# A vision tower of 128 images on one core: local outputs transposed right behind their addition, and the instruction orders of four engines written anew

## The chip, the cores and the metric

The kernel runs on one NeuronCore of a Trainium2 chip. A core has five engines that run side by side, each through its own queue in program order, and that meet at semaphores: TensorE (PE; its weight loads are shown apart as PEld), VectorE (DVE), ScalarE (ACT), GpSimd (POOL) and SyncE (SP), which here only starts transfers. The metric is the time of one execution on the device in microseconds (us), the median of several.

## What is computed

128 images of 3 x 84 x 84 go through four stages, the width being C = 256 throughout:

```
pe   = conv(x, conv_w, 14x14 patches)           # 36 patches per image, in 4 windows of 3 x 3
red  = mean of a window's 9 patches             # 4 rows per image
q    = ln(red) @ la_wq ; k, v = ln(pe) @ la_wkv # attention of each window's mean over its 9 patches, 8 heads
local_out = red + agg @ la_proj_w + la_proj_b   # "lo": one row per window
gk, gv = ln(local_out) @ ga_wkv                 # one class query attends over the 4 windows
patch_out = local_out @ mod_w + mod_b           # tokens 1 to 4
cls_out = cls + gagg @ ga_proj_w + ga_proj_b    # token 5; token 0 is a constant row
h += attention(ln(h))                           # causal, 16 heads, over the 6 tokens
h += (round(ln(h)/s) clipped) @ (ternary - 1) + bias
h += gated linear attention(ln(h))              # a state that decays from token to token
h += expert[floor(ln(h) . wr) mod 8](ln(h))     # 8 experts, 256 -> 1024 -> 256
```

Every token attends to earlier tokens only, so token t can be worked off as soon as window t-1 is done. patch_out needs local_out itself; only gk and gv need its normalised form.

## The kernel before

The 128 images lie on the 128 partitions, one image each. Every engine's work up to the experts is a list of named steps, `kind.index`, written out by hand in the table ORDER; the engine runs down its list, and a step begins with waits on the semaphores of what it needs. TensorE takes one step after the other, so a step whose wait isn't met holds up all that stand behind it.

The steps by name, where they matter here:
- For patch p: XT turns the pixels, CA and CB are the two halves of the convolution into the bank pConv, HT turns the normalised patch, KV multiplies it by la_wkv into the bank pKV (ACT copies it out in KE). DVE's BS and XH normalise the patch; POOL's CP, RA, RM and RS copy pixels, add up the window's mean and take reciprocal roots.
- For window w: W0 to W2 make the query from the mean; L0 and L1 are its scores against the first six and the last three patches, L2 the shift, L3 the softmax and the weighing of the values, L4 their sum (for the last window, TensorE adds them up itself while it turns them: W3.3). W3 turns the result, W4 multiplies it by la_proj, and DVE's step W4 adds the mean: that is `lo`. W5 turns lo, W6 multiplies it by mod_w (then DVE adds mod_b: token w+1, semaphore h_ready), W7 multiplies the normalised lo by ga_wkv.
- X0 to X2 are the attention of the class row over the windows, which gives token 5.
- For token t: S1 and S2 are its query, key and value, A1 to A3 its softmax attention, S3 and S4 the output projection, S5 and S6 the ternary product, S7 and S8a to S8d the products of the gated layer, G1 its scores, G3a the decay of the state, G3b its weighing, G2 a normalisation, S10 and S11 the last product; S11b ends with the token's row, and DVE's last S11b starts the routing to the experts.
- E0 to E2 work off token 0's expert row ahead of the others.
- F.n are n filler products of 128 columns on TensorE into a bank that nobody reads.

In each token's and window's chain a normalisation goes through two engines: DVE takes moments (two instructions), POOL adds epsilon and takes the power -0.5 (two instructions), DVE or ACT applies it.

What W5 is before, on TensorE and on ACT: one step that waits for the normalised row (`lohat`), turns lo and the normalised row into two halves of the bank pHT, and signals once; ACT copies the first half, scales the second, and signals `loT_ready` once, for W6 and W7 alike:

```
pe.wait_ge(s["lohat"], i + 1)
claim("pHT")
turn(lo[:, :], pHT)
turn(xh_w, pHT, C).then_inc(s["loT_T"], 1)
hand("pHT", "loT_ready", i + 1)
```

`claim` waits until the last reader of a bank is done, `hand` names the next reader. DVE's step W4 is the addition and, behind it in the same step, the moments of lo.

Behind the listed steps come the routing (DVE, some TensorE), the scatter of the token rows, and twelve tiles of 128 rows through their experts, whose weights SP loads.

Of the kernel before, what the change touches and what calls it, by code (L numbers as in the profile page):

```python
# [96 lines left out]
HE.20 KE.19 CE.25 HE.21 KE.20 S8c.0 S8d.0 S3.1 W3.1 S9a.0 S9b.0 KE.21 HE.22 CE.26 S8b.0 HE.23 KE.22 XE.27 W5.1 KE.23 XE.28 S7.1 HE.24 S8a.1 W7.1 W1.2
S8c.1 S8d.1 W2.2 S9b.1 S9a.1 S8b.1 KE.24 HE.25 S10.0 XE.29 CE.27 KE.25 HE.26 KE.26 CE.28 S10.1 HE.27 XE.30 L3.2 KE.27 S1.2 CE.29 XE.31 CE.30 XE.32
W3.2 CE.31 XE.33 HE.28 XE.34 CE.32 KE.28 W5.2 CE.33 XE.35 HE.29 E0.0 CE.34 W7.2 S1.3 HE.30 KE.29 KE.30 HE.31 CE.35 S3.2 KE.31 HE.32 E1.0 KE.32 W1.3
S3.3 W2.3 HE.33 E1.1 E1.2 KE.33 HE.34 E1.3 KE.34 HE.35 KE.35 S7.2 S7.3 L3.3 S8a.2 S8b.2 S8d.2 S9b.2 S8b.3 S8a.3 S8c.2 S8d.3 S9b.3 S8c.3 S9a.2 S9a.3  # L100
# [4 lines left out]
RA.6 RS.6 CP.11 RA.7 RS.7 CP.12 RA.8 RM.0 RS.8 W0.0 CP.13 W2.0 RA.9 RS.9 CP.14 RA.10 RS.10 CP.15 RA.11 RS.11 CP.16 CP.17 RA.12 RS.12 RA.13 CP.18 RA.14
RS.13 CP.19 RS.14 RA.15 CP.20 W4.0 RS.15 CP.21 S4b.0 RA.16 RS.16 S4a.0 RA.17 CP.22 RM.1 RS.17 W0.1 S1a.1 RA.18 S1b.1 W2.1 RS.18 S6.0 CP.23 RA.19 CP.24
RS.19 RA.20 CP.25 RS.20 RA.21 RS.21 CP.26 RA.22 RS.22 CP.27 RA.23 RS.23 CP.28 RA.24 RA.25 RS.24 RS.25 G3b.0 S4a.1 S4b.1 RS.26 W4.1 RA.26 RM.2 CP.29
W0.2 S6.1 W2.2 CP.30 G2.0 CP.31 S1b.2 G3b.1 RA.27 RS.27 G2.1 S11.0 S1a.2 RA.28 CP.32 RS.28 S11.1 RA.29 CP.33 RA.30 CP.34 CP.35 RS.29 RS.30 RA.31 W4.2
# [7 lines left out]
CB.15 W4.0 S3.0 XT.18 CA.16 KV.12 CB.16 W5.0 S4.0 XT.19 Z5.0 W7.0 CA.17 HT.13 CB.17 HT.14 S5.0 C2.0 XT.20 CA.18 W6.0 CB.18 S6.0 S1.1 KV.13 S2b.1 CA.19
S2a.1 W1.1 XT.21 CB.19 W2.1 HT.15 S7.0 XT.22 KV.14 CA.20 S8a.0 CB.20 HT.16 KV.15 CA.21 XT.23 CB.21 HT.17 KV.16 CA.22 XT.24 HT.18 CB.22 KV.17 XT.25
CA.23 HT.19 CB.23 KV.18 CA.24 XT.26 HT.20 CB.24 KV.19 CA.25 S8c.0 CB.25 HT.21 KV.20 CA.26 S8d.0 S3.1 W3.1 KV.21 S4.1 HT.22 CB.26 W4.1 HT.23 S8b.0
KV.22 S5.1 XT.27 W5.1 S6.1 KV.23 XT.28 S7.1 HT.24 W6.1 XT.29 S8a.1 W7.1 S8c.1 W1.2 S8d.1 W2.2 S8b.1 HT.25 KV.24 S10.0 CA.27 CB.27 KV.25 HT.26 S11.0
# [1505 lines left out]
```

## Time and profile before

| | |
|---|---|
| median of 3 runs | 463.06 us (462.93 to 463.27) |
| the profiled execution's own time | 461.32 us |
| its span, first to last instruction | 459.5 us |
| PE busy | 438.6 us, 95% |
| DVE busy | 279.4 us, 61% |
| POOL busy | 182.6 us, 40% |
| ACT busy | 154.4 us, 34% |
| share of PE in the chain that ended last | 72% (DVE 14%, POOL 6%) |
| granted TensorE clock, mean | 0.995 |

The profile is of one execution; 1.8 us of its time lie outside the span. Start times in rows are us from the span's first instruction. TensorE's fp32 products go through the array twice, so a step of two products shows as four matmuls. The filler products count as PE busy like any other.

### The profile page before, as it was taken

How to read it: one execution, taken by the hardware profiler on the slowest of the kernel's cores; microseconds unless marked ns; L12 is line 12 of the kernel's file. 1: busy time of each engine (PE TensorE's matmuls, PEld its weight loads, DVE VectorE, ACT ScalarE, POOL GpSimd, SP SyncE). 2: the span in 40 equal slices, each digit the busy share in tenths (PEclk: the TensorE clock that was granted, in tenths of full speed). 3: DMA queues.
4: the chain of work that ended last, by engine and by line, in shares of the span. 5: the costliest groups of instructions: out<-in, count | busy, mean ns of one | idle time of the engine just before them, and what ended most of it. 6: DMA issues, size and time to landing. Idle time of an engine off the chain costs nothing.

```text
span 459.5 us, 7349 instructions
## 1 busy us (share of the span) xinstructions
PE 438.6 (95%) x2391; PEld 340.1 (74%) x2391; DVE 279.4 (61%) x641; ACT 154.4 (34%) x412; POOL 182.6 (40%) x304
## 2 busy tenths in 40 slices
...
GB/s 321 364 260 232 163 276 175 104 1 0 3 1 0 1 1 1 1 91 123 1 9 176 5 21 0 1 2 0 1 0 1 288 103 347 377 367 367 369 335 13
DMA packets 36143, 56.28 MB, mean 122 GB/s; under 512 B 4559, under 2 KB 27311, under 8 KB 36112
## 3 DMA queue, kind: packets, MB, share of 16 engines
...
q8 instruction: 17, 0.28, 0.3%
q14 instruction: 14, 0.11, 0.1%
...
## 4 chain that ended last, share of the span: by engine, by line
PE 72%; DVE 14%; POOL 6%; issue 3%; DMA 3%; ACT 1%; SPq 0%; POOLq 0%; DVEq 0%; ACTq 0%
PE pConv L901 16%; PE pKV L823 15%; PE pM L823 9%; PE pM L1169 9%; PE pXm L887 3%; PE pHT L829 2%; DMA sorted_rows<-pay,sloti 2%; PE pConv L1157 2%; PE pXl L1157 2%; PE pHT L1157 2%; PE pXm L1157 2%; POOL vd L777 2%; DVE att L1218 2%; PE pXm L860 2%; DVE prod L1217 2%
## 5 line engine op out<-in xcount | busy, mean ns | idle before, releaser
L901 PE MATMUL pConv<-cwT,xTm 128*128 128x256 f32 x288 | 73.9, 381 | 0.8 <-ACT vecT L555 0.7
L823 PE MATMUL pKV<-la_wkv,xhT 128*128 128x512 f32 x144 | 67.8, 593 | 0.0
L901 PEld LDWEIGHTS pConv<-cwT,xTm 128*128 128x128 f32 x288 | 50.8, 190 | 13.5 <-issue 8.5
L1169 PE MATMUL pM<-arena,kv 128*128 128x256 f32 x192 | 44.5, 386 | 0.0
L811 POOL DMA_INDIRECT out<-kv x12 | 11.7, 974 | 81.1 <-DVE kv L1578 81.1
L941 PEld LDWEIGHTS pXm<-w_qkv,cst 128*128 128x128 f32 x352 | 41.6, 192 | 2.2 <-issue 2.0
L941 PE MATMUL pXm<-w_qkv,cst 128*128 128x128 f32 x352 | 43.1, 276 | 0.0
L716 POOL TENSOR_TENSOR red_sum<-red_sum,pe_sb 128x256 f32<-128x256 f32 x32 | 27.1, 846 | 38.9 <-ACT pe_sb L533 38.4
L823 PEld LDWEIGHTS pKV<-la_wkv,xhT 128*128 128x128 f32 x144 | 26.0, 190 | 19.5 <-issue 18.2
L1169 PEld LDWEIGHTS pM<-arena,kv 128*128 128x128 f32 x192 | 36.4, 195 | 4.7
L539 ACT ACTIVATE xhT<-pHT,vecT 128x128 f32<-128x128 f32 x72 | 29.2, 458 | 24.6 <-PE pKV L823 12.7
L705 POOL COPY xp<-arena 128x588 f32<-128x588 f32 x36 | 26.2, 729 | 21.6 <-PE pXl L887 15.2
L659 ACT ACTIVATE kv<-pXl,kv 128x128 f32<-128x128 f32 x24 | 7.5, 365 | 77.0 <-PE pXl L1157 77.0
L1271 DVE BATCH_NORM_STATS2 bnp<-pe_sb 128x6 f32<-128x256 f32 x36 | 15.1, 419 | 28.8 <-ACT pe_sb L533 28.6
L552 ACT COPY kv<-pKV 128x512 f32<-128x512 f32 x36 | 21.1, 585 | 30.1 <-PE pKV L823 30.1
L524 ACT COPY xTm<-pXm 128x512 f32<-128x512 f32 x36 | 21.2, 590 | 29.5 <-PE pConv L901 22.6
L1568 DVE TENSOR_SCALAR kv<-pXm,kv 128x128 f32<-128x128 f32 x24 | 7.3, 346 | 36.9 <-PE pXm L1157 36.9
L1276 DVE TENSOR_SCALAR pe_sb<-pe_sb,mvp,rsp 128x256 f32<-128x256 f32 x36 | 17.8, 494 | 17.4 <-POOL rsp L692 17.1
L611 ACT COPY xT<-pT 128x256 f32<-128x256 f32 x24 | 9.0, 376 | 50.4 <-PE pT L836 25.2
L692 POOL TENSOR_TENSOR rsp<-rsp,mhalf 128x1 f32<-128x1 f32 x36 | 22.3, 619 | 3.0
L887 PEld LDWEIGHTS pXm<-cst,xp 128*128 128x128 f32 x144 | 17.7, 141 | 5.8 <-issue 3.7
L887 PE MATMUL pXm<-cst,xp 128*128 128x128 f32 x144 | 21.6, 273 | 0.0
...
## 6 DMA issues: line engine op xcount, KB each, us to landing
...
arena<-in_x SPq DMA_DIRECT2D x6, 1764.0 KB, 11.7
...
```

The costliest lines, as they stand in the source:

```text
L524: a.copy(xTm[:, i % 2, :], pXm[0:P, :]).then_inc(s["xm_ready"], 1)
L539: ins = a.activation(xhT[:, k, :], pHT[:, k * P:(k + 1) * P], ACT.Identity, scale=vecT[:, 4 + k:5 + k], bias=vecT[:, 6 + k:7 + k])
L552: a.copy(kv[:, i % KVRING, :], pKV[:, :]).then_inc(s["kv_ready"], 1)
L692: return g.tensor_tensor(dst, dst, mhalf[:, 0:dst.shape[1]], ALU.pow)
L705: g.tensor_copy(xp[:, i % 2, :].rearrange("p (r w) -> p r w", w=PS), strip[:, b, :, col:col + PS]).then_inc(s["xp_ready"], 1)
L716: g.tensor_tensor(red_sum[:, :], red_sum[:, :], src, ALU.add).then_inc(s["red_added"], 1)
L823: ins = pe.matmul(dst, lhs(k), w[:, k, n0:n1], start=(k == 0), stop=(k == KC - 1))
L887: ins = pe.transpose(dst, xp[:, i % 2, c * P:c * P + k], ident)
L901: ins = pe.matmul(pConv[:, 0:C], l, cwT[0:k, c, :], start=(c == 0), stop=(c == NCH - 1))
L941: pe.matmul(pXm[:, 0:P], ident, w_qkv[:, 0, 0:P], start=True, stop=True)
L1157: ins = pe.matmul(hid[pair][:, (c % 2) * P:(c % 2 + 1) * P], w1b[b][:, k, c * P:(c + 1) * P], xsT[b][:, k * P:(k + 1) * P], start=(k == 0) ...
L1169: ins = pe.matmul(yb[b][:, 0:C], hT[:, c, :], w2b[b][:, c, :], start=(c == 0), stop=(c == FC - 1))
```

## The change

Three things change:
- TensorE's and ACT's step W5 becomes two. W5a turns lo as soon as DVE's addition has signalled `lo_ready`, and ACT copies it and signals; W5b turns the normalised row when `lohat` is there, into the same first half of the bank, and ACT scales it and signals again. `loT_T` and `loT_ready` now count two for a window: W6 waits for the odd count, W7 for the even one.
- DVE's step W4 keeps the addition alone; the moments of lo are a step W4b of their own, which the order may place later.
- The four orders are written anew, fillers included: 176 filler products before, 152 now. No instruction is added or taken away but those fillers.

The code of it:

```diff
@@ -585,11 +586,13 @@
                 elif kind == "W3":
                     a.wait_ge(s["aggT_T"], i + 1)
                     a.copy(xT_w[:, 0:C], pHT[:, 0:C]).then_inc(s["aggT_ready"], 1)
-                elif kind == "W5":
-                    a.wait_ge(s["loT_T"], i + 1)
-                    a.copy(xT_w[:, 0:C], pHT[:, 0:C])
+                elif kind == "W5a":
+                    a.wait_ge(s["loT_T"], 2 * i + 1)
+                    a.copy(xT_w[:, 0:C], pHT[:, 0:C]).then_inc(s["loT_ready"], 1)
+                elif kind == "W5b":
+                    a.wait_ge(s["loT_T"], 2 * i + 2)
                     for k in range(KC):
-                        ins = a.activation(xT_w[:, C + k * P:C + (k + 1) * P], pHT[:, C + k * P:C + (k + 1) * P],
+                        ins = a.activation(xT_w[:, C + k * P:C + (k + 1) * P], pHT[:, k * P:(k + 1) * P],
                                            ACT.Identity, scale=vecT[:, 12 + k:13 + k], bias=vecT[:, 14 + k:15 + k])
                     ins.then_inc(s["loT_ready"], 1)
                 elif kind == "W7":
@@ -1015,19 +1018,23 @@
                     claim("pKV")
                     product(pKV[:, 0:C], lhs_w, la_proj, 0, C).then_inc(s["proj_done"], 1)
                     hand("pKV", "lo_ready", i + 1)
-                elif kind == "W5":
+                elif kind == "W5a":
+                    pe.wait_ge(s["lo_ready"], i + 1)
+                    claim("pHT")
+                    turn(lo[:, :], pHT).then_inc(s["loT_T"], 1)
+                    hand("pHT", "loT_ready", 2 * i + 1)
+                elif kind == "W5b":
                     pe.wait_ge(s["lohat"], i + 1)
                     claim("pHT")
-                    turn(lo[:, :], pHT)
-                    turn(xh_w, pHT, C).then_inc(s["loT_T"], 1)
-                    hand("pHT", "loT_ready", i + 1)
+                    turn(xh_w, pHT).then_inc(s["loT_T"], 1)
+                    hand("pHT", "loT_ready", 2 * i + 2)
                 elif kind == "W6":
-                    pe.wait_ge(s["loT_ready"], i + 1)
+                    pe.wait_ge(s["loT_ready"], 2 * i + 1)
                     claim("pKV")
                     product(pKV[:, 0:C], lhs_w, mod_w, 0, C).then_inc(s["patch_done"], 1)
                     hand("pKV", "h_ready", i + 1)
                 elif kind == "W7":
-                    pe.wait_ge(s["loT_ready"], i + 1)
+                    pe.wait_ge(s["loT_ready"], 2 * i + 2)
                     claim("pKV")
                     product(pKV[:, :], lambda k: xT_w[:, C + k * P:C + (k + 1) * P], ga_wkv, 0, 2 * C).then_inc(s["gkv_done"], 1)
                     hand("pKV", "gkv_ready", i + 1)
@@ -1314,7 +1321,7 @@
                 elif kind == "W1":
                     v.wait_ge(s["redrs"], i + 1)
                     if i:
-                        v.wait_ge(s["loT_T"], i)
+                        v.wait_ge(s["loT_T"], 2 * i)
                     v.tensor_scalar(xh_w, red[:, :], mv_["red"][:, i, 0:1], rs_["red"][:, i:i + 1], ALU.subtract, ALU.mult).then_inc(s["redhat"], 1)
                 elif kind in ("L0", "L1"):
 
@@ -1339,17 +1346,17 @@
                 elif kind == "L4":
                     w0 = (i % 2) * NPW
                     if i:
-                        v.wait_ge(s["loT_T"], i)
+                        v.wait_ge(s["loT_T"], 2 * i)
                     fold(agg[:, :], NPW, kv[:, w0:w0 + NPW, C:2 * C]).then_inc(s["agg_ready"], 1)
                 elif kind == "W4":
                     v.wait_ge(s["proj_done"], i + 1)
                     v.wait_ge(s["redT_T"], i + 1)
                     v.wait_ge(s["redb_ready"], i + 1)
                     v.tensor_tensor(lo[:, :], pKV[:, 0:C], red[:, :], ALU.add).then_inc(s["lo_ready"], 1)
+                elif kind == "W4b":
                     v.wait_ge(s["lo_ready"], i + 1)
                     moments("lo", i, [lo[:, :]], "lostat")
                 elif kind == "W5":
-                    v.wait_ge(s["redT_T"], i + 1)
                     v.wait_ge(s["lors"], i + 1)
                     v.tensor_scalar(xh_w, lo[:, :], mv_["lo"][:, i, 0:1], rs_["lo"][:, i:i + 1], ALU.subtract, ALU.mult).then_inc(s["lohat"], 1)
                 elif kind == "W6":
```

Of the table of orders, one line of DVE's before and the line that holds the same window's steps now:

```diff
-L0.3 S4a.3 S5.2 S6.2 S4b.3 S5.3 S6.3 L1.3 E2.0 L2.3 L3.3 S8.2 G1.2 G1.3 S8.3 G1b.2 G1b.3 G3a.2 G3b.2 W4.3 G3a.3 W5.3 G3b.3 G2a.2 G2a.3 G2b.2 X0a.0
+G3b.3 W4.3 G2a.3 W4b.3 G2b.3 W5.3 W6.3 S1.4 S11a.3 X0a.0 S2a.4 X0b.0 A1.4 S2b.4 X2.0 A2.4 S1.5 A3.4 S2a.5 S2b.5 A1.5 S4a.4 A2.5 S4b.4 A3.5 S5.4 S11b.3
```

What the new orders do is seen in three places.

**TensorE around the last patch.** First before: the row `pKV<-la_wkv,xhT` is KV.35, the last patch's product. Behind it stand token 0's expert rows (`pConv<-arena,kv`, E2), and the gated layer's products of tokens 2 and 3, in this order: S7 (`pT<-cst,pay`), S8d (`w_vg`), S8a (`w_gk`, 16 x 128), S8b (`w_qk`), S8c (128 x 256, from `hb`).

```order
L823 MATMUL pKV<-la_wkv,xhT 128x512 x2
L935 MATMUL pConv<-arena,kv 128x256 x2
L829 MATMUL pT<-cst,pay 128x128 x2
...
L829 MATMUL pT<-cst,pay 128x128 x2
L823 MATMUL pM<-w_vg,xT 128x512 x2
L1099 MATMUL pT<-xT,w_gk 16x128 x2
L823 MATMUL pM<-w_qk,xT 128x512 x2
L1108 MATMUL pT<-w_gk,hb 128x256
...
L823 MATMUL pM<-w_qk,xT 128x512 x2
...
L823 MATMUL pM<-w_vg,xT 128x512 x2
```

And the same place now:

```order
L826 MATMUL pKV<-la_wkv,xhT 128x512 x2
L938 MATMUL pConv<-arena,kv 128x256 x2
L832 MATMUL pT<-cst,pay 128x128 x2
L938 MATMUL pConv<-arena,kv 128x256 x2
L1106 MATMUL pT<-xT,w_gk 16x128 x2
L938 MATMUL pConv<-arena,kv 128x256 x2
L1115 MATMUL pT<-w_gk,hb 128x256
L938 MATMUL pConv<-arena,kv 128x256 x2
L826 MATMUL pM<-w_qk,xT 128x512 x2
L826 MATMUL pM<-w_vg,xT 128x512 x2
```

Token 2's products of the gated layer have gone ahead of KV.35 (two of 512 columns are left behind it where there were four), and two of the four E2 steps have come from ahead of it to behind it.

**TensorE from the last window's turn to its token.** The row `pHT<-cst,kv` is W3.3, `la_proj` W4.3, `pHT<-cst,agg` the turn of lo, `pHT<-cst,pay` that of the normalised lo, `ga_wkv` W7.3, `mod_w` W6.3, and `pXm<-w_qkv,cst` are fillers. Before:

```order
L836 MATMUL pHT<-cst,kv 128x128 x18
...
L823 MATMUL pKV<-la_proj,k 128x256 x2
L941 MATMUL pXm<-w_qkv,cst 128x128 x14
L829 MATMUL pHT<-cst,agg 128x128 x2
L829 MATMUL pHT<-cst,pay 128x128 x2
L941 MATMUL pXm<-w_qkv,cst 128x128 x6
L823 MATMUL pKV<-ga_wkv,k 128x512 x2
...
L823 MATMUL pKV<-mod_w,k 128x256 x2
```

Now:

```order
L839 MATMUL pHT<-cst,kv 128x128 x18
...
L826 MATMUL pKV<-la_proj,k 128x256 x2
L944 MATMUL pXm<-w_qkv,cst 128x128 x5
L832 MATMUL pHT<-cst,agg 128x128 x2
...
L826 MATMUL pKV<-mod_w,k 128x256 x2
...
L832 MATMUL pT<-cst,xh 128x128 x2
L832 MATMUL pHT<-cst,pay 128x128 x2
L832 MATMUL pT<-cst,pay 128x128 x2
L826 MATMUL pM<-w_out,xT 128x256 x2
L826 MATMUL pKV<-ga_wkv,k 128x512 x2
```

W6.3 has come from behind W7.3 to right behind the turn of lo; the turn of the normalised row has gone behind it, and S1.4 (`pT<-cst,pay`), the first step of token 4, stands ahead of W7.3.

**DVE from the last window's weighing to the addition.** The row `kv<-kv,att 128x9x256` is the end of L3.3, `agg<-pKV,red` the addition in W4.3. Before:

```order
L1259 TENSOR_TENSOR kv<-kv,att 128x9x256
L1447 SCALAR_TENSOR_TENSOR xh<-pT,rs_h,bc_bgk 128x256
L1449 SCALAR_TENSOR_TENSOR o<-xh 128x256
L1217 TENSOR_TENSOR prod<-k,q 128x768
L1218 TENSOR_REDUCE att<-prod 128x48
L1217 TENSOR_TENSOR prod<-k,q 128x1024
...
L1457 SCALAR_TENSOR_TENSOR xh<-xh,o 128x256 x2
L1462 TENSOR_TENSOR vd<-vd,xh 128x512
L1259 TENSOR_TENSOR prod<-vd,att 128x768
L1266 TENSOR_REDUCE o<-prod 128x256
L1348 TENSOR_TENSOR agg<-pKV,red 128x256
```

And now, as far as W6.3 (`pay<-pKV,bc_mod_b`):

```order
L1266 TENSOR_TENSOR kv<-kv,att 128x9x256
...
L1464 SCALAR_TENSOR_TENSOR xh<-xh,o 128x256
L1224 TENSOR_TENSOR prod<-k,q 128x1024
L1225 TENSOR_REDUCE att<-prod 128x64
L1469 TENSOR_TENSOR vd<-vd,xh 128x768
L1266 TENSOR_TENSOR prod<-vd,att 128x1024
L1273 TENSOR_REDUCE o<-prod 128x256
L1355 TENSOR_TENSOR agg<-pKV,red 128x256
L1215 BN_STATS bn_y<-o 128x6
...
L1215 BN_STATS bn_lo<-agg 128x6
...
L1361 TENSOR_SCALAR pay<-agg,mv_lo,rs_lo 128x256
L1364 TENSOR_TENSOR pay<-pKV,bc_mod_b 128x256
```

Gone from between are token 2's scores (128x768), its decay (128x512), weighing and sum; token 3's decay, weighing and sum have come from behind the addition to ahead of it. The moments of lo (`bn_lo`) no longer stand right behind the addition, and the class row's scores (`gkv<-gkv,gq`), which stood ahead of W6.3, have gone behind it.

## Rows read from the trace of the kernel before

**Rows 1.** Busy time of each engine by stretch: us, instructions, clock, DMA, GB/s.
```profile
12.00:246.00 234.00, 232.05 (x1059) 164.69 (x1060) 158.14 (x362) 110.65 (x294) 125.47 (x223) 1.00 0.32 92
246.00:287.00 41.00, 37.54 (x208) 27.05 (x206) 35.59 (x66) 14.23 (x37) 13.44 (x24) 1.00 0.11 33
287.00:350.00 63.00, 59.00 (x399) 48.47 (x400) 50.53 (x97) 10.86 (x29) 24.18 (x31) 1.00 0.00 1
```

**Rows 2.** Timeline of PE: start, us, line, tile, shape, count [idle before, releaser].
```profile
230.38 0.44 PE L829 MATMUL pHT<-cst,pay 128*128 128x128 f32 x2 [0.79 <-DVE pay L1318]
```

**Rows 3.** Chain that ended last: start, us, engine, tile, line, count; 244 to 320.
```profile
244.09 1.72 PE pKV L823 x4
...
249.69 0.54 PE pT L1099 x4
...
319.12 0.62 PE pT L1108 x2
```

**Rows 4.** Timeline of DVE, 246 to 272.
```profile
246.59 0.96 DVE L1217 TENSOR_TENSOR kv<-kv,pay 128x768 f32<-128x768 f32 x1 [1.30 <-ACT kv L552]
...
249.78 0.28 DVE L1252 TENSOR_REDUCE asum<-att 128x8 f32<-128x72 f32 x1 [0.33 <-ACT att L584]
...
253.08 0.48 DVE L1447 SCALAR_TENSOR_TENSOR xh<-pT,rs_h,bc_bgk 128x256 f32<-128x256 f32 x1
...
258.09 1.22 DVE L1218 TENSOR_REDUCE att<-prod 128x64 f32<-128x1024 f32 x1
...
265.53 0.42 DVE L1348 TENSOR_TENSOR agg<-pKV,red 128x256 f32<-128x256 f32 x1
...
266.55 0.94 DVE L1462 TENSOR_TENSOR vd<-vd,xh 128x768 f32<-128x768 f32 x1
268.36 0.41 DVE L1354 TENSOR_SCALAR pay<-agg,mv_lo,rs_lo 128x256 f32<-128x256 f32 x1 [0.86 <-POOL rs_lo L692]
268.69 1.22 DVE L1259 TENSOR_TENSOR prod<-vd,att 128x1024 f32<-128x1024 f32 x1
269.94 1.95 DVE L1266 TENSOR_REDUCE o<-prod 128x256 f32<-128x1024 f32 x1
```

**Rows 5.** Timeline of PE, 258 to 270.
```profile
258.47 4.29 PE L836 MATMUL pHT<-cst,kv 128*128 128x128 f32 x36
...
263.21 1.13 PE L823 MATMUL pKV<-la_proj,k 128*128 128x256 f32 x4 [0.24 <-ACT k L587]
...
268.83 0.44 PE L829 MATMUL pHT<-cst,agg 128*128 128x128 f32 x2 [1.36 <-DVE pay L1354]
```

**Rows 6.** Timeline of DVE, 274 to 288.
```profile
274.05 1.22 DVE L1217 TENSOR_TENSOR gkv<-gkv,gq 128x1024 f32<-128x1024 f32 x1
...
279.66 0.42 DVE L1357 TENSOR_TENSOR pay<-pKV,bc_mod_b 128x256 f32<-128x256 f32 x1
...
287.40 1.49 DVE L1217 TENSOR_TENSOR prod<-k,q 128x1280 f32<-128x1280 f32 x1
```

**Rows 7.** Chain that ended last, 332 to 350.
```profile
332.55 4.38 POOL vd L777
...
349.50 0.43 DVE pay L1492
```

**Rows 8.** Timeline, 300 to 328: two weighings of one shape, and a POOL product.
```profile
300.13 1.49 DVE L1259 TENSOR_TENSOR arena<-v,att 128x1280 f32<-128x1280 f32 x1
...
326.97 2.02 DVE L1259 TENSOR_TENSOR prod<-vd,att 128x1280 f32<-128x1280 f32 x1
...
327.72 1.85 POOL L783 TENSOR_TENSOR pay<-hb,bc_gamma 128x256 f32<-128x256 f32 x1
```

**Rows 9.** A window of 1 us, columns as in rows 1; granted clock third from last.
```profile
376.00:377.00 1.00, 0.27 (x2) 0.28 (x3) 0.00 (x0) 0.00 (x0) 0.00 (x0) 0.52 0.16 55
```

**Rows 10.** Chain that ended last, two expert tiles of the same work.
```profile
377.42 4.52 PE pM L1169 x16
...
385.73 3.46 PE pM L1169 x16
```

More of the change, by code:

```diff
@@ L97 @@
[L97 to L100, printed above, removed]
@@ L102 @@
+HE.31 E0.0 CE.34 W5b.2 KE.31 HE.32 W7.2 CE.35 KE.32 S3.3 HE.33 E1.0 W1.3 S10.2 KE.33 HE.34 W2.3 E1.1 KE.34 HE.35 E1.2 E1.3 KE.35 S7.3 S8a.3 L3.3 S8c.3
+S8b.3 S8d.3 S9a.3 S9b.3 W3.3 W5a.3 S10.3 W5b.3 S1.4 W7.3 X0.0 X1.0 S1.5 S3.4 S3.5 S7.4 S8a.4 S8d.4 S8c.4 S8b.4 S9a.4 S9b.4 S7.5 S8a.5 S8d.5 S8c.5
+S8b.5 S9a.5 S10.4 S9b.5 S10.5
 """,
     "pool": """
-T2.0 CP.0 CP.1 CP.2 RA.0 CP.3 RS.0 CP.4 RA.1 CP.5 RS.1 CP.6 RA.2 S1b.0 RS.2 CP.7 T1.0 RA.3 RS.3 CP.8 RA.4 RS.4 CP.9 RA.5 S1a.0 RS.5 CP.10 C1.0 C2.0
@@ L105 @@
[L105 to L108, printed above, removed]
@@ L116 @@
[L116 to L119, printed above, removed]
@@ new lines @@
+XT.15 CB.13 HT.12 KV.11 S8b.0 CA.14 XT.16 CB.14 KV.12 CA.15 W3.0 CB.15 W4.0 CA.16 XT.17 CB.16 XT.18 S10.0 CA.17 W5a.0 XT.19 S11.0 W6.0 W5b.0 CB.17
+HT.13 S1.1 W7.0 CA.18 XT.20 CB.18 S2a.1 KV.13 S2b.1 W1.1 XT.21 CA.19 HT.14 CB.19 KV.14 XT.22 HT.15 CA.20 W2.1 S3.1 HT.16 KV.15 S4.1 CB.20 KV.16 XT.23
+HT.17 CA.21 S5.1 CB.21 S6.1 KV.17 CA.22 XT.24 S7.1 HT.18 CB.22 S8a.1 HT.19 S8d.1 S8c.1 CA.23 S8b.1 KV.18 CB.23 XT.25 HT.20 KV.19 CA.24 XT.26 CB.24
+W3.1 KV.20 HT.21 XT.27 CA.25 W4.1 CB.25 W5a.1 KV.21 S10.1 XT.28 HT.22 W6.1 S11.1 HT.23 S1.2 KV.22 S2b.2 S2a.2 W5b.1 KV.23 CA.26 HT.24 CB.26 W7.1 HT.25
@@ new lines @@
+XT.29 CA.27 KV.24 S3.2 CB.27 KV.25 W1.2 CA.28 XT.30 CB.28 W2.2 S4.2 XT.31 CA.29 HT.26 CB.29 HT.27 KV.26 CA.30 XT.32 CB.30 KV.27 HT.28 CA.31 XT.33 S5.2
+CB.31 HT.29 KV.28 CA.32 S6.2 CB.32 KV.29 W3.2 XT.34 CA.33 S7.2 W4.2 S8a.2 S8b.2 S8c.2 W5a.2 S8d.2 W6.2 HT.30 XT.35 CB.33 S1.3 KV.30 S2a.3 S2b.3 CA.34
+HT.31 E0.0 CB.34 W5b.2 KV.31 CA.35 HT.32 W7.2 CB.35 KV.32 S3.3 HT.33 E1.0 S4.3 W1.3 S10.2 KV.33 HT.34 S11.2 W2.3 S5.3 HT.35 E1.1 KV.34 E1.2 S6.3 E1.3
+KV.35 E2.0 S7.3 E2.1 S8a.3 E2.2 S8c.3 E2.3 S8b.3 S8d.3 W3.3 F.1 W4.3 F.5 W5a.3 F.1 W6.3 F.1 S10.3 W5b.3 S1.4 S11.3 W7.3 S2b.4 S2a.4 F.17 X1.0 F.1 X2.0
@@ new lines @@
+W0.0 XH.8 BS.9 S4b.0 W1.0 S5.0 S6.0 XH.9 BS.10 XH.10 BS.11 L0.0 XH.11 L1.0 BS.12 L2.0 S8.0 XH.12 L3.0 G1b.0 L4.0 G1.0 BS.13 G3b.0 BS.14 G2a.0 XH.13
+BS.15 XH.14 G2b.0 W4.0 XH.15 W4b.0 BS.16 W5.0 XH.16 S11a.0 W6.0 S1.1 S11b.0 BS.17 K0.0 XH.17 W0.1 W1.1 BS.18 S2a.1 A1.1 XH.18 A2.1 BS.19 S2b.1 A3.1
+XH.19 L0.1 S4a.1 BS.20 S4b.1 XH.20 S5.1 S6.1 BS.21 L1.1 XH.21 L2.1 BS.22 L3.1 S8.1 L4.1 G1.1 XH.22 G1b.1 BS.23 G3a.1 G3b.1 XH.23 BS.24 G2a.1 XH.24
+W4.1 G2b.1 W4b.1 BS.25 W5.1 XH.25 W6.1 S1.2 S11a.1 S2b.2 S11b.1 S2a.2 A1.2 A2.2 BS.26 A3.2 XH.26 W0.2 W1.2 BS.27 XH.27 L0.2 S4a.2 BS.28 BS.29 L1.2
```

47 lines of the change are left out of this document (23 added, 24 removed).

## Prediction

> **What bounds the kernel now.** I read the busy times by stretch first, because the program has three parts with different limits [rows 1]. From 12 to 246 us, up to the last patch's product, TensorE is busy for 232.05 of 234.00 us while DVE has 158 us of work: there TensorE's list of steps sets the time, and DVE has 76 us to spare. From 246 to 350 both are about as busy as can be seen, but TensorE's share is padded with fillers; what sets the time is the chain of the last window and of tokens 4 and 5, whose steps are mostly DVE's (35.6 of 41 us, then 50.5 of 63). From 350 on come routing and experts, 109.5 us of the span of 459.5, in which nothing is edited.
>
> So the change can do three things: alter TensorE's content ahead of the last patch's product, alter the chain behind it, and add or remove stalls of TensorE in the first part. I take each from the rows.
>
> **First part: +4.2 us.** The chain of waits gives TensorE's pitch: 1.72 us for a step of 512 columns (244.09, KV.35 itself), so 0.86 for 256; 0.54 and 0.62 for the two small products of the gated layer; 0.22 for a turn (0.44 for two) [rows 3, 5]. By the orders, what goes ahead of KV.35 is token 2's S7, S8a, S8b, S8c, S8d, S10 and S11: 0.22 + 0.54 + 1.72 + 0.62 + 1.72 + 0.22 + 0.86 = 5.9 us. What goes behind it is E2.0 and E2.1, 2 x 0.86 = 1.7. As TensorE is full there, KV.35 ends 4.2 us later, at 250.0 for 245.8, if stalls stay as they are. Those are small: three waits of TensorE for a normalised row, the longest of them 0.79 us, at 230.38 [rows 2], and a few of 0.2 to 0.4, about 2.5 us in all when each step's start is held against the start and pitch of the one before. That bounds a gain here to 2.5. A loss has no such bound; I went through the new order at the places where DVE gives TensorE something just in time (the first token's attention, each query, the ternary product), and found between 0 and 0.7 us at each, so I leave the sum of stalls unchanged and take 0 to 6 for the range. DVE's added work there, about 9.6 us of token 2, fits in the 76 us that it has to spare.
>
> **From the last scores to token 4's first scores: -12.2 us.** I count from the start of L1.3, DVE's last three scores, at 246.59, 0.9 behind the end of KV.35 [rows 3, 4]; that distance is KE.35's copy and stays. Before, the landmarks are: addition at 265.53 = 18.9; token 4's row (W6) at 279.66 = 33.1; its first scores (A1.4) at 287.40 = 40.8 [rows 4, 6].
>
> *To the addition: 14.9 for 18.9.* The new DVE list behind L1.3 is S8.3, L3.3, E2, G1b.3, G1.3, G3a.3, G3b.3, then the addition. The shift L2.3 ends at 2.6. S8.3 waits for S8c.3 on TensorE: 0.86 + 0.22 + 0.86 + 0.54 + 0.86 + 0.62 = 4.0 us behind KV.35, or 3.2 here; its two instructions take 0.9. L3.3 takes 3.3 (249.78 to 253.08). E2 and G1b take 0.42 each like any 256 columns; G1.3 2.5 (1.22 twice without disturbance), G3a.3 0.94, G3b.3 3.2 (268.69 to 271.9) [rows 4]. Together 3.2 + 0.9 + 3.3 + 0.8 + 2.5 + 0.9 + 3.2 = 14.8, with a gap 14.9. TensorE is ready before that: L3.3 ends at 7.4, S8b.3 and S8d.3 end at about the same time, W3.3's turn takes 4.0, copy and la_proj 1.7, so 13.2. Before, that same turn could only start at 258.47, 5.4 us after its input, since S8b.3 and S8d.3 stood ahead of it and waited for ACT [rows 5].
>
> *To token 4's row: 3.6 for 14.1.* Before, the addition is followed by moments, root and normalised row (268.36, 2.8 us later), the turn of both halves waits for that at 268.83, and W7.3 goes ahead of W6.3; then DVE takes up W6 only behind G3b.3, G2 and the class row's scores (274.05 to 279.66) [rows 4 to 6]. Now W5a, its copy and W6.3's product need 0.22 + 0.37 + 0.86 and four hand-overs of some 0.2, so the product is there 2.4 us behind the addition. But DVE's list has G2a.3, W4b.3, G2b.3 and W5.3 ahead of W6.3, and W5.3 waits for POOL, which has the root of G2 ahead of lo's: 2.8 + 0.4 = 3.2, and 0.4 for the normalised row itself. So the row starts at 18.5. Without the split it would wait for turn, copy and product after the normalised row, some 2.3 us more: of 10.5 us the split gives 2.3, the order the rest.
>
> *To the first scores: 10.1 for 7.7.* The class row's attention now lies here. Behind token 4's row (end 18.9) TensorE has S1.4, S11.3, W7.3, and ACT copies keys and values: 22.8. Scores and softmax of the class row take 4.7 (274.05 to 279.66 less 0.9 of G2b), token 4's query and key 0.95 in between: A1.4 starts at 28.6 for 40.8 [rows 6].
>
> **From there to the last row: +1.4 us.** Before, A1.4 to the last S11b takes 287.40 to 349.93 = 62.5 [rows 6, 7]. The pieces are the same; I laid the new DVE list out with the durations of that stretch. Token 4's softmax ends at 8.3 and token 5's q, k, v are in by 11.7, its scores done at 16.3. The last output projection (24 turns on TensorE, behind S6.4) arrives at 28.8 after 3 us in which DVE waits. Token 5's ternary product comes back at 35, but DVE takes it up behind G1.4 at 37.8. Its products of the gated layer end on TensorE at 42.4, z at 44.3, and the gate, after four functions and a copy on ACT, at 46.9. In the old order POOL's last decay starts at 332.55 = 45.1 and takes 4.4, and from its end to the last row's end are 13.0 [rows 7]; now token 4's S11 lies ahead of that, which takes 0.8 off: 46.9 + 4.4 + 12.2 = 63.5, and 0.4 for the contention below.
>
> DVE and POOL get in each other's way in this trace: a weighing of 128x1280 takes 1.49 us alone and 2.02 while POOL multiplies, and POOL's product beside it, of only 256 columns, 1.85 [rows 8]. The Trainium skill says in the GPSIMD Engine Reference, section "Key points", that GpSimd shares its SBUF interfaces with VectorE and contends with DVE instructions that have two SBUF inputs. This trace agrees, 0.5 us a time. By the rule alone, with G3b.4 beside POOL as before, nothing would be added; by the row, one more collision would.
>
> **The sum.** 4.2 - 12.2 + 1.4 = -6.6. The profiled execution's span goes from 459.5 to 452.9 and its own time from 461.32 to 454.7. The median of the runs lies 1.74 above it, so 456.5.
>
> **Fillers.** 24 fewer of 0.22 us. TensorE's granted clock is 1.00 through the first three stretches [rows 1]. It falls to 0.52, about the lower level of 1.2 GHz, between 376 and 377, where TensorE has had next to nothing to do (0.27 us) [rows 9], and the tile then worked takes 4.52 us for 3.46 [rows 10]. The Trainium skill, TensorE: Matmul & The Clock Gate, section "Why this matters for your kernels", advises against idle gaps between bursts of products, and so speaks against leaving fillers out. I found no such empty stretch of TensorE in the new tail; a fall would cost about 1 us of products that DVE mostly hides.
>
> **Rivals.**
> - *The first part tightens too.* The 2.5 us of stalls go (the wait at 230.38 is met by an order that gives W1.3 more room), and the collision above doesn't happen: 456.5 - 2.5 - 0.4 = 453.6. For it: three of the stalls stand at W1 and W5, the steps that were moved or split. Against: more of DVE's work now has to be in time.
> - *The tail gives back half.* Tokens 4 and 5 now go one behind the other, so each late hand-over on token 5's chain adds up: five or six of 0.8 us (a stage of ACT or POOL busy with token 4) would lengthen the last stretch by 5: 461.5. For it: ACT's and POOL's lists serve both tokens there. Against: POOL has 24 us of work in 63.
> - *The head stalls: slower.* TensorE goes strictly down its list. With token 1's to 3's chains ahead of KV.35, each of their steps that comes before DVE is done holds up the patches behind it. 463.06 is passed when such stalls grow by 6.6 us, and slower by 0.2% from 7.5: some 15 steps that are 0.5 us late, of about 45 such steps. At 9 us it would be 465.5. Against: DVE is 68% busy there, and the old order had three such waits.
> - *The split alone matters, the orders cancel.* Then 2.3 us at the last window would be nearly all, against 4.2 in the first part: 462 to 463.5, no change. Against it stands the long list that left the stretch ahead of the addition.
>
> **How the numbers follow.** My forecast has 0.58, its own range 454.5 to 459.5; the tighter head 0.17; half given back 0.11; no change 0.06; stalled head 0.08. Faster by over 0.2% are the first three, 0.86; 0.2% is about what a measurement of this kernel can tell from no change. Range: 453.0 to 461.0 holds the first two and part of the third.
>
> **What would show it.** KV.35's row 3 to 6 us later than 244.09; the addition about 14.9 us behind the last scores, token 4's row 3.6 behind it; A1.4 about 28.6 behind the last scores; the last normalised row 63 to 64 us behind A1.4; everything after it as before. I am wrong if KV.35 ends over 8 us later, if POOL's last decay starts over 50 us behind A1.4, or if the clock falls before 350.

## The result and the profile after

The changed kernel takes 454.69 us (median of 4 runs, 454.36 to 454.99) beside 463.0 (461.06 to 463.27): a ratio of 0.983, interval 0.981 to 0.985. On another chip the two took 456.34 and 462.96, 0.986 (0.984 to 0.989), which is 6.6 us where the first pair differs by 8.3. The profiled execution's span is 452.8 us for 459.5.

| landmark | before | forecast | measured |
|---|---|---|---|
| last scores (L1.3) start | 246.59 | +4.2 | 249.57 (+3.0) |
| from there: addition | 18.9 | 14.9 | 15.6 |
| token 4's row | 33.1 | 18.5 | 19.0 |
| token 4's first scores (A1.4) | 40.8 | 28.6 | 28.6 |
| from A1.4: last decay starts | 45.1 | 46.9 | 46.8 |
| from A1.4: end of the last row | 62.5 | 63.9 | 64.3 |
| from there to the end of the span | 109.6 | 109.6 | 110.4 |
| span | 459.5 | 452.9 | 452.8 |

Busy times of after by stretch, cut at the same places of the program (columns as in [rows 1]):

```profile
12.00:249.00 237.00, 236.39 (x1073) 166.30 (x1074) 168.59 (x380) 116.84 (x305) 130.73 (x231) 1.00 0.31 87
249.00:278.00 29.00, 26.69 (x149) 19.66 (x147) 24.46 (x43) 8.46 (x22) 8.03 (x13) 1.00 0.24 79
278.00:342.00 64.00, 59.36 (x398) 48.07 (x397) 51.22 (x100) 11.47 (x30) 25.93 (x33) 1.00 0.00 1
```

The first part is 3 us longer and TensorE fills it but for 0.6 us; DVE has 10.5 us more there. The stretch up to token 4's first scores shrinks from 41 to 29 us: DVE's work in it goes from 35.6 to 24.5, since token 2's steps have moved into the first part, and its idle time nearly stays (5.4 and 4.5 us). The third stretch is 1 us longer. The timeline of DVE shows the landmarks that answer to [rows 4, 6]:

```profile
249.57 0.96 DVE L1224 TENSOR_TENSOR kv<-kv,pay 128x768 f32<-128x768 f32 x1 [1.64 <-ACT kv L553]
...
265.19 0.42 DVE L1355 TENSOR_TENSOR agg<-pKV,red 128x256 f32<-128x256 f32 x1
...
268.52 0.42 DVE L1364 TENSOR_TENSOR pay<-pKV,bc_mod_b 128x256 f32<-128x256 f32 x1
...
272.67 1.23 DVE L1224 TENSOR_TENSOR gkv<-gkv,gq 128x1024 f32<-128x1024 f32 x1 [0.91 <-ACT gkv L600]
...
278.16 1.49 DVE L1224 TENSOR_TENSOR prod<-k,q 128x1280 f32<-128x1280 f32 x1
...
342.03 0.41 DVE L1499 TENSOR_SCALAR pay<-pay,mv_h,rs_h 128x256 f32<-128x256 f32 x1 [0.76 <-POOL rs_h L695]
```

The last of these lines is the last row. Token 4's row now stands ahead of the class row's scores (272.67), not behind them. And the timeline of TensorE at the last window, as in [rows 5]: the turn of the addition goes 0.5 us behind its start, the product 0.9 later, both ahead of the turn of the normalised row (268.66).

```profile
265.67 0.44 PE L832 MATMUL pHT<-cst,agg 128*128 128x128 f32 x2 [1.38 <-DVE agg L1355]
265.94 0.39 PE L944 MATMUL pXm<-w_qkv,cst 128*128 128x128 f32 x2
266.57 1.13 PE L826 MATMUL pKV<-mod_w,k 128*128 128x256 f32 x4 [0.24 <-ACT k L591]
...
268.66 0.44 PE L832 MATMUL pHT<-cst,pay 128*128 128x128 f32 x2 [0.45 <-DVE pay L1361]
```

The stretch without edits differs too. TensorE, before, at the second expert tile, and after, at the second to fourth: the wait for scattered rows is there in both (3.06 and 1.81 us), the wait of 1.58 us for a weight matrix only after.

```profile
376.73 0.69 PE L829 MATMUL pT<-cst,kv 128*128 128x128 f32 x2 [3.06 <-DMA kv<-sorted_rows]
```

```profile
369.06 0.44 PE L832 MATMUL pT<-cst,kv 128*128 128x128 f32 x2 [1.81 <-DMA kv<-sorted_rows]
369.34 3.62 PE L1176 MATMUL pM<-arena,kv 128*128 128x256 f32 x16
...
382.21 1.15 PE L1164 MATMUL pXm<-kv,arena 128*128 128x128 f32 x8 [1.58 <-DMA arena<-in_L_ffn_W]
```

### The profile page after: what moved, and what is told of

Its sections match the earlier page's. It is cut to its first block, busy times and chain, and to the rows that moved or that the text cites. A ratio compares the mean times of both kernels' runs of the same rounds, so it can differ in the third digit from the quotient of the medians.

```text
span 452.8 us, 7255 instructions
## 1 busy us (share of the span) xinstructions
PE 433.0 (96%) x2343; PEld 333.3 (74%) x2343; DVE 279.9 (62%) x641; ACT 155.5 (34%) x412; POOL 184.5 (41%) x304
## 4 chain that ended last, share of the span: by engine, by line
PE 68%; DVE 17%; DMA 5%; POOL 4%; issue 4%; ACT 2%; SPq 0%; POOLq 0%; DVEq 0%; ACTq 0%
PE pConv L904 16%; PE pKV L826 15%; PE pM L826 8%; PE pM L1176 7%; PE pXm L890 3%; PE pHT L832 2%; DVE att L1225 2%; DMA sorted_rows<-pay,sloti 2%; DMA arena<-in_L_ffn_W 2%; PE pXm L1164 2%; PE pHT L1164 2%; PE pXl L1164 2%; PE pConv L1164 2%; DVE prod L1224 2%; PE pXm L863 2%
## 5 line engine op out<-in xcount | busy, mean ns | idle before, releaser
L1176 PE MATMUL pM<-arena,kv 128*128 128x256 f32 x192 | 43.5, 380 | 0.0
L944 PE MATMUL pXm<-w_qkv,cst 128*128 128x128 f32 x304 | 37.0, 275 | 0.0
L944 PEld LDWEIGHTS pXm<-w_qkv,cst 128*128 128x128 f32 x304 | 36.0, 192 | 1.2 <-issue 1.0
L708 POOL COPY xp<-arena 128x588 f32<-128x588 f32 x36 | 24.2, 676 | 26.5 <-PE pXl L890 19.4
L534 ACT COPY pe_sb<-pConv 128x256 f32<-128x256 f32 x36 | 13.4, 373 | 28.7 <-PE pConv L904 28.5
L694 POOL TENSOR_SCALAR rs_h<-mv_h 128x1 f32<-128x1 f32 x24 | 7.0, 292 | 37.0 <-DVE mv_h L1218 36.7
```

What stands on the lines that cost most here:

```text
L708: g.tensor_copy(xp[:, i % 2, :].rearrange("p (r w) -> p r w", w=PS), strip[:, b, :, col:col + PS]).then_inc(s["xp_ready"], 1)
L944: pe.matmul(pXm[:, 0:P], ident, w_qkv[:, 0, 0:P], start=True, stop=True)
L1176: ins = pe.matmul(yb[b][:, 0:C], hT[:, c, :], w2b[b][:, c, :], start=(c == 0), stop=(c == FC - 1))
```

## The experiments

The theory to be tested: the order gives most of the gain, in the stretch between the last scores and token 4's first scores; the split gives a part that only the new order can use; TensorE's content sets the first part. The rivals: the split alone does it; token 4's row has slack; the first part has slack.

**1. The split in the old orders** (split_only).

```diff
 # after's steps, before's orders, on TensorE and ACT:
-W5.i
+W5a.i W5b.i
 # on DVE:
-W4.i
+W4.i W4b.i
```

> The code of after (turn of the addition and turn of its normalised row as two steps, moments as a step of their own) with the four old orders, the two halves standing where the one step stood. My theory: the order brings most of the gain and the split needs it, since DVE takes up token 4's row only behind the class row's scores there; so the time is that of before within 1 us (462 to 464), token 4's row stays at 33 us behind the last scores. Rival (the split alone matters): the row comes 2.3 us earlier or more and the time is 461 or less.

Measured 465.3 us beside 463.13, slower by 2.2 us: ratio 1.006 (1.004 to 1.008). Behind the last scores nothing moves: addition 18.95, row 33.02, first scores 40.76. The loss is in the first part, whose end comes 3.1 us later. TensorE, at the first two windows:

```profile
95.39 0.38 PE L832 MATMUL pHT<-cst,agg 128*128 128x128 f32 x2
96.75 0.41 PE L832 MATMUL pHT<-cst,pay 128*128 128x128 f32 x2 [0.98 <-ACT k L591]
...
162.59 0.41 PE L832 MATMUL pHT<-cst,agg 128*128 128x128 f32 x2 [0.23 <-ACT xhT L540]
163.97 0.41 PE L832 MATMUL pHT<-cst,pay 128*128 128x128 f32 x2 [0.97 <-ACT k L591]
```

Both halves are turned into the first half of pHT, so the second waits for ACT's copy of the first, which stands behind the patches' copies on ACT: 0.98, 0.97 and 0.88 us at three windows, 2.8 of the 3.1 us. The new order sets other work between the two turns. The split alone is worth nothing and costs 2.2 us by the medians, 3.0 in the profiled executions.

**2. The last window unsplit in the new order** (w3_unsplit).

```diff
-W4.3 F.5 W5a.3 F.1 W6.3 F.1 S10.3 W5b.3 S1.4
+W4.3 F.5 F.1 F.1 S10.3 W5.3 W6.3 S1.4
```

> After with one thing undone: in the last window both halves are turned in one step again, behind the normalised row, and token 4's product stands behind it; the orders are else those of after. My theory: token 4's row 2.3 to 2.6 us later and with it the whole tail, time 457.0 (456.5 to 457.8). Rival (the class row's chain sets token 4's scores, so its row has slack): 455.5 or less.

461.97 us, 5.6 to 7.3 us over after's two medians and far above both forecasts. Token 4's row starts 23.1 behind the last scores, for 19.0, and the first scores 34.3, for 28.6. DVE's wait for the product of that row, TensorE, and its windows:

```profile
273.00 0.42 DVE L1378 TENSOR_TENSOR pay<-pKV,bc_mod_b 128x256 f32<-128x256 f32 x1 [4.01 <-PE pKV L833]
```

```profile
268.16 0.44 PE L839 MATMUL pT<-cst,xh 128*128 128x128 f32 x2 [3.06 <-DVE xh L1502]
...
270.88 2.08 PE L833 MATMUL pKV<-mod_w,k 128*128 128x256 f32 x4 [1.17 <-ACT k L593]
```

```profile
268.00:270.00 2.00, 1.07 (x6) 0.62 (x6) 0.52 (x2) 0.62 (x2) 0.54 (x1) 1.00 0.00 0
270.00:272.00 2.00, 1.12 (x3) 0.94 (x4) 0.00 (x0) 0.83 (x3) 0.00 (x0) 0.50 0.00 0
```

After standing still for 3.06 us and more, TensorE works at the lower clock from 270 on (0.50, that is 1.2 GHz), and the product takes 2.08 us for 1.13. So the edit mixed two things: a longer path and a lower clock.

**3. The same, with TensorE kept busy** (w3_unsplit_fill): `F.18 S10.3 F.1 W5.3 F.5 W6.3 F.2 S1.4`.

> The last window's two halves turned in one step again, as in the run before of that edit, but with fillers set into the places where TensorE then stood still (18 ahead of the output turn of token 3, 5 ahead of token 4's product). Theory now: of the 5.8 us that token 4's first scores came later there, about 3.2 are the longer path (turn, copy, scaling of both halves, product, all behind the normalised row) and the rest is the granted clock, which fell to 0.50 from 270 to 277; with the clock held the scores come 3.0 to 3.6 us later than in after, and the time is 457.5 to 458.5. Rival (the whole 5.8 us is the path): 460.3 or more.

458.59 us, 0.1 above the forecast time. The first scores of token 4 come 31.77 behind the last scores for 28.59: 3.2 us, inside the forecast, and what follows up to the last row is as in after (64.27). The granted clock is 1.00 from 264 to 282, and the product has its 1.13 us again (TensorE, then DVE):

```profile
270.70 1.13 PE L833 MATMUL pKV<-mod_w,k 128*128 128x256 f32 x4
```

```profile
271.87 0.42 DVE L1378 TENSOR_TENSOR pay<-pKV,bc_mod_b 128x256 f32<-128x256 f32 x1 [3.07 <-PE pKV L833]
...
281.52 1.48 DVE L1238 TENSOR_TENSOR prod<-k,q 128x1280 f32<-128x1280 f32 x1
```

So the split is worth 3.2 us in the new order, and the other 2.6 us of experiment 2 were the clock.

**4. Token 4's row behind the class row's scores again** (row_late).

```diff
 # DVE
-W5.3 W6.3 S1.4 S11a.3 X0a.0 S2a.4
+W5.3 S11a.3 X0a.0 W6.3 S1.4 S2a.4
 # TensorE (ACT's S1.4 and W7.3 change places)
-F.1 W6.3 F.1 S10.3 W5b.3 S1.4 S11.3 W7.3 S2b.4
+F.6 S10.3 W5b.3 S11.3 W7.3 W6.3 F.12 S1.4 S2b.4
```

> After with one place of DVE's list undone: token 4's row stands behind the class row's scores again, and on TensorE its product behind keys and values, as before; the split stays. Theory: token 4's row starts about 6.5 us later (25.5 behind the last scores), but the class row's attention fills half of the gap, so token 4's first scores come 3 to 4 us later, and the time is 458.2 (457.5 to 459). Rival (the row's delay goes through whole): 461 or more. Rival (the row has slack): 455.5 or less.

460.58 us. The row starts 25.9 behind the last scores (7.0 later), the first scores 33.2 (4.6 later): more than the theory's 3 to 4, less than the rival's 7. The time is above the theory's 457.5 to 459; 1.3 us of that lie in the last stretch (111.7 us for 110.4). DVE, and the row's product on TensorE:

```profile
275.49 0.42 DVE L1364 TENSOR_TENSOR pay<-pKV,bc_mod_b 128x256 f32<-128x256 f32 x1
...
280.15 0.48 DVE L1393 SCALAR_TENSOR_TENSOR q<-pM,rs_h,bc_b_qkv 128x256 f32<-128x256 f32 x1 [3.56 <-PE pM L826]
...
282.78 1.48 DVE L1224 TENSOR_TENSOR prod<-k,q 128x1280 f32<-128x1280 f32 x1
```

```profile
272.74 1.10 PE L826 MATMUL pKV<-mod_w,k 128*128 128x256 f32 x4 [0.77 <-ACT gkv L600]
```

The class row's attention covers part of the way from the row to the query, and 3.56 us are left in which DVE waits for it. The row's place is worth 4.6 us, more than the split. It is a place on two lists: the product ends at 273.8, 24.3 behind the last scores, so TensorE's order alone keeps the row back for over 5 of the 7.0 us, and DVE's for the rest. No run moves one list without the other.

**5. More work for TensorE in the first part** (head_plus): the products of three patches are made twice.

```diff
+if i in (14, 20, 26):
+    product(pKV[:, :], lambda k: xhT[:, k, :], la_wkv, 0, 2 * C)
 product(pKV[:, :], lambda k: xhT[:, k, :], la_wkv, 0, 2 * C).then_inc(s["kv_done"], 1)
```

> After with the products of patches 14, 20 and 26 made twice, which adds 3 x 1.72 = 5.2 us of TensorE's work ahead of the last patch and nothing else. My theory (TensorE's content sets the time of the first part, so each us moved ahead of the last patch's product costs one): 459.9, at least 459. Rival (waits in the first part take up added work, as the first part grew by 2.8 us where 4.2 were moved into it): 458 or less.

460.44 us. The last scores start at 254.08 for 249.57:

```profile
254.08 0.96 DVE L1226 TENSOR_TENSOR kv<-kv,pay 128x768 f32<-128x768 f32 x1 [1.64 <-ACT kv L553]
```

Of 5.16 us added, 4.5 come through, and behind them the landmarks are as in after (15.62, 18.94, 28.58, 64.27). In the eleven profiles whose first part is that of after the last scores start between 249.24 and 250.05, so it may be 4.0 to 4.8. TensorE's content sets the first part, to eight or nine tenths.

**6. Without the tail's fillers** (no_fill): every F step is left out.

> After without the 152 fillers of the tail. My theory: the granted clock falls to about 0.5 in parts of the stretch from 249 to 342 us, but most of the products there lie beside DVE's work, so the time grows by 1 to 3 us (455.5 to 458). Rival (products on the chain of the tail, about 20 us at the full clock, all double while the clock is low): 461 or more. A third outcome, no fall of the clock: 454 to 455.

462.57 us: 6 to 8 us slower than after; my theory fell, and the time is the rival's, though the clock was down in parts of the stretch only and not all products doubled. Windows of 2 us in which the clock is down, and a step of the chain that has the lower clock, the 24 turns of token 5's attention, which take 2.84 us in after:

```profile
298.00:300.00 2.00, 0.00 (x0) 0.00 (x0) 1.79 (x9) 0.00 (x0) 0.96 (x3) 0.50 0.00 0
304.00:306.00 2.00, 1.80 (x9) 1.75 (x10) 1.55 (x5) 0.00 (x0) 0.72 (x1) 0.50 0.00 0
...
336.00:338.00 2.00, 0.00 (x0) 0.00 (x0) 1.97 (x2) 0.00 (x0) 1.86 (x3) 0.50 0.00 0
344.00:346.00 2.00, 2.00 (x5) 1.20 (x5) 0.74 (x2) 0.00 (x0) 0.00 (x0) 0.50 0.00 0
```

```profile
304.60 4.31 PE L838 MATMUL pT<-cst,arena 128*128 128x128 f32 x24
```

Up to the first scores it costs 0.7 us, from there to the last row 4.4, and behind it 2.3, of which 1.0 lies ahead of the scatter (13.8 us from the last row for 12.8) and the other 1.3 within what the stretch behind the last row varies by anyway. Such turns and products stand in the chain with DVE waiting behind them (4.77 us there for 3.35 in after), so DVE does not hide them. The Trainium skill, TensorE: Matmul & The Clock Gate, section "Why this matters for your kernels", advises against idle gaps between bursts of products; this run agrees, at some 6 us.

**7. Token 4's last steps later** (s11_late). In after, DVE does S11a.4 when the last decay ends, and the last weighing, at 329.98, starts 0.8 us behind it:

```profile
325.00 4.17 POOL L780 TENSOR_TENSOR vd<-vd,xh 128x1280 f32<-128x1280 f32 x1 [2.00 <-ACT xh L636]
...
329.25 0.80 DVE L1495 CUSTOM_DVE_ANT_0 o<-pay,bc_wr 128x256 f32<-128x256 f32 x1
...
329.98 2.27 DVE L1266 TENSOR_TENSOR prod<-vd,att 128x1536 f32<-128x1536 f32 x1
```

```diff
 # DVE
-S11a.4 G3b.5 S11b.4 G2a.5 G2b.5 S11a.5 S11b.5
+G3b.5 G2a.5 G2b.5 S11a.4 S11a.5 S11b.4 S11b.5
 # POOL
-S11.4 G2.5 S11.5
+G2.5 S11.4 S11.5
```

> After with token 4's last steps moved: its two last DVE steps from both sides of the last weighing to behind the last gated output, where DVE waits 2.1 us for TensorE, and POOL's root for it behind that of token 5. Theory: the last weighing starts with the decay's end and not 0.8 us behind it, and a 0.4 us step leaves the chain: 1.1 us earlier, 453.4 to 454.0. Rival (POOL's gain products beside the weighing set its time, or TensorE stands still longer and the clock falls): no gain, 454.5 or more.

The last row ends 63.13 us behind A1.4 for 64.28: the 1.15 us came. The time is 454.72, above the forecast of 453.4 to 454.0. It was taken on another chip than after's times; its ratio to before there, 0.981 (0.978 to 0.983), doesn't tell a gain over after's first (0.983). In the profiled execution the rest of the span took 111.1 us for 110.4. TensorE at the second expert tile there:

```profile
368.53 0.44 PE L832 MATMUL pT<-cst,kv 128*128 128x128 f32 x2 [3.19 <-DMA kv<-sorted_rows]
368.80 5.31 PE L1176 MATMUL pM<-arena,kv 128*128 128x256 f32 x16
```

TensorE waits 3.19 us for scattered rows, and the output product behind it takes 5.31 us for 3.62, at a granted clock of 0.50 from 370 to 372. Whether that is where the 1.15 us went isn't shown: over the other profiles the rest of the span takes 109.5 to 112.7 us, with the lower clock at that tile and without it.

**8. A weight matrix earlier** (early_w1).

```diff
+sp.wait_ge(s["hid_done"], 4)
+load_w1(e2, 0)
 sp.wait_ge(s["scattered"], 16 * NS)
 # ... and in load_tile the next tile's load_w1 goes behind this tile's load_b2
```

> After with one DMA issued earlier: the first weight matrix of expert tile 2, whose buffer is free when the tile before it has made its hidden row, is issued ahead of SyncE's wait for the scattered rows, and each later one behind the other loads of the tile before. Theory (the last stretch, 109.6 us before and 110.4 after, in which nothing was edited, hangs on the landing of weights: TensorE waits 1.58 us for one at tile 3): that wait goes, the time falls by 1.2 to 2.5 us, 452.2 to 453.5. Rival (the transfers share the same bandwidth, whenever they are issued): within 0.4 us of after.

457.92 us (456.41 to 460.36): the forecast gain did not come. That it is slower than after isn't shown: its ratio to before on the same chip is 0.986 (0.984 to 0.989), which is after's on its second chip. The profiled execution is the longest of four, with a span of 458.3 us beside 454.3 to 456.0, and what follows is read from it alone. A piece of its chain of waits, and the same piece of after's:

```profile
356.13 13.89 DMA sorted_rows<-pay,sloti
```

```profile
355.26 10.45 DMA sorted_rows<-pay,sloti
```

The scatter of the rows takes 3.4 us longer beside that transfer of 1 MB (10.5 to 12.0 us in the profiles without it), and TensorE waits 6.64 us for the rows. In the same execution the granted clock fell in the tail, to 0.50 from 267 to 270, behind a wait of 1.40 us for the addition: the same place and order in which after waits 1.38 and keeps its clock. It cost 1.0 us.

**9. to 12. Attempts at a better version.** The changed kernel was run again as a base line (after_again); the others are experiment 7 with fillers in the place of its 3.19 us wait (s11_fill), the same with another order on SyncE's list (s11_fill_sp), and s11_fill with five fillers more ahead of the addition (s11_fill2).

```diff
 # s11_fill
 hidden(1, 1, 16, False)
+for _ in range(10):
+    pe.matmul(pT[:, 0:P], ident, w_qkv[:, 0, 0:P], start=True, stop=True)
 turn_rows(0, 16)
 # s11_fill_sp, SyncE: behind load_w2(e, b); ... and the first such load ahead of the loop
+sp.wait_ge(s["hid_done"], 4 * n)
+load_w1(e_next, 1 - b)
 sp.wait_ge(s["ysb_ready"], n - 1)
 load_b2(e, b)
```

> The changed kernel unaltered, beside the two below on one chip, as their base line: 454.4 to 455.0 by its first timing.

> The run that moved token 4's last steps, and ten fillers in the place where TensorE then waited 3.19 us for the rows of expert tile 2 and the granted clock fell (an output product of 5.31 us for 3.62). Theory (the 1.15 us that the move gave in the tail were lost there): the clock holds, the output product takes 3.6, and the time is 1.0 to 1.6 us under after. Rival (what follows waits for the landing of weights whatever TensorE does): within 0.5 us of after.

> The same, and on SyncE's list the next tile's first weight matrix ahead of the load of this tile's last bias, which waits there for a result of DVE; for tile 3 it is then issued 1.5 us earlier. Theory (the landing of that matrix, 9.6 us after its issue, sets the start of tile 3): another 1.2 to 1.8 us less, 2.2 to 3.4 us under after. Rival (DMA engines are full there, an earlier issue lands no sooner): as the run without it.

> The run with token 4's last steps moved and ten fillers ahead of tile 2's rows, and five fillers more in TensorE's wait of 1.4 us ahead of the last window's addition. In one execution of another variant with the same order there the granted clock fell behind that wait to 0.50 from 268 to 270, and the class row's scores came 1.0 us later. Theory (after stands at the edge there, in some executions): no change in a profiled execution in which the clock holds, the median up to 0.5 us lower than without them: 453.9 to 454.7. Rival (the five fillers end late and hold up the addition's turn): 455 or more, the addition's turn later.

On one chip after took 456.34 us (455.2 to 457.59), over the 454.4 to 455.0 expected, s11_fill 454.73 (453.72 to 455.57) and s11_fill_sp 454.40 (454.02 to 455.35). The fillers keep the clock: the output product takes 3.62, and TensorE then meets waits for weights. Its timeline in s11_fill:

```profile
368.15 0.44 PE L832 MATMUL pT<-cst,kv 128*128 128x128 f32 x2 [0.18 <-DMA kv<-sorted_rows]
368.42 3.62 PE L1176 MATMUL pM<-arena,kv 128*128 128x256 f32 x16
372.63 1.15 PE L1164 MATMUL pXm<-kv,arena 128*128 128x128 f32 x8 [0.59 <-DMA arena<-in_L_ffn_W]
...
377.45 3.71 PE L1176 MATMUL pM<-arena,kv 128*128 128x256 f32 x16 [0.77 <-DMA arena<-in_L_ffn_W]
```

So s11_fill is 1.6 us under after on the same chip, as its theory said. How much of it is the move and how much the fillers isn't shown: s11_late, without them, took 454.72 on another chip, and the last stretch takes 110.6 us here for 111.1 there. The other order of loads gave 0.3, within the spread, as its rival said. s11_fill2 took 455.06 (454.16 to 455.72) on another chip: the wait ahead of the addition is 0.30 us there instead of 1.38, nothing is held up, and no gain can be told. The best version that I found is s11_fill, by some 1.6 us, with runs that overlap.

## Why the prediction was right, point by point

That the span came out at 452.8 us for 452.9 is partly luck: the first part was put 1.2 us too long, the tail 0.35 and the last stretch 0.8 too short. The mechanisms held in the main, and the pieces are as follows.

**First part (+4.2, measured +3.0).** The content was right; what I left unchanged shrank. Waits of over 0.1 us in TensorE's timeline between the first patch and the last patch's product sum to 1.46 us before and 0.50 after, and after's first patch began 0.3 us earlier. So part of the rival "the first part tightens too" came true: the wait at 230.38 [rows 2] is gone. Experiment 5 shows that content counts there. Over the profiles with this first part the growth is 2.7 to 3.5 us.

**To the addition (14.9, measured 15.6), to the row (3.6 behind it, measured 3.3), to the first scores (28.6, measured 28.6).** DVE's list and its durations carried these; that the third is met to 0.1 us is luck, as +0.7, -0.3 and -0.5 cancel. That the addition comes earlier because token 2's steps have left DVE's list is read from the timelines; no run puts them back. The overshoot to the addition: S8.3 came 3.4 us behind the last scores, where I had 3.2; G3a.3 took 1.2 for 0.94 and the product of G3b.3 1.63 for 1.22, while POOL made its own products beside them (from 260.0 to 263.8): the contention that I had put into the tail alone. One reading of the rows was off, without consequence: ahead of the old turn at 258.47 TensorE waited for ACT for 0.32 us only, and the rest of the 5.4 us was its own products.

**What the split gives (2.3 of 10.5).** Undersized: 3.2 with the clock held (experiment 3). What I had not seen is that the split also keeps TensorE at work, and that without it the clock falls.

**From the first scores to the last row (+1.4, measured +1.75).** The last decay starts 46.84 behind them (I had 46.9). The rest was 17.4 us for my 17.0: the 0.8 us that I took off for token 4's S11 did not come, since its DVE step stands between the decay and the weighing, as experiment 7 shows by moving it away (1.15 us, a step behind the weighing included).

**The contention of DVE and POOL (0.4).** It is there, in more places than I priced: the last weighing takes 2.27 us for 1.77 before (token 4's, though, 1.61 for 2.02), and the custom operation of S11a.4 takes 0.80 us beside POOL's products, and 0.39 alone. No run here takes POOL's work away, so its cost on the whole was not measured.

**The stretch without edits (0, measured +0.8).** Here I had no term. Over all kernels here it took 109.5 to 112.7 us, apart from early_w1 (115.0). Up to the scatter it is 12.8 us in all but no_fill, and the scatter takes 10.5 to 12.0, but for early_w1's 13.9. What follows takes 85.9 us in the two profiles with the old orders and 86.5 to 88.3 in the others, 87.1 in after; waits for rows and weights stand there, but why it is longer stays open.

**The median (1.74 above the profiled execution).** This is the step that made 456.5 out of 454.7, and nothing carries it over from one kernel to the other: the profiled execution of before was a short one. Its 459.5 us stand beside spans of 459.3 to 463.5 in its later executions, while that of after (452.8) lay at the upper end of its first four (452.3 to 452.8). Where after was run again, its median of 456.34 us is 0.84 above its profiled execution and meets the 456.5 by chance; there the medians differ by 6.6 us, which is the sum that I had worked out, and in the first pair by 8.3.

**Fillers (about 1 us for a fall of the clock).** For one fall the price is near: 1.0 us in early_w1's execution, 2.6 in experiment 2. For the many falls without fillers it is some 6 (experiment 6), and DVE does not hide them. In after the clock held up to the last row, so nothing hung on it. It fell 4 us behind that row, to 0.50 from 347 to 350; the sign "if the clock falls before 350" came by its letter, but the way to the scatter took 12.8 us as before.
